# Squaring the attention tile before gating it, in a two-layer fp32 decoder on one core

## The edit

In step V ScalarE now squares pv first. VectorE's gate product waits for that square (semaphore la_sq) and no longer for the matmul; the gate product, and no longer the square, releases pv. VectorE adds the square to sumsq right behind the gate product, before it forms act_lo. ScalarE's wait ahead of the gate's sigmoid goes by the new meaning of pv_done. The wait for the context reload no longer asks for the last additions. The same instructions run in the same number.

```diff
--- before.py
+++ after.py
@@ -230,8 +230,8 @@
         sx_nm, sx_exp, sx_sm, sx_rc, sx_pn = (sem(n) for n in ("sx_nm", "sx_exp", "sx_sm", "sx_rc", "sx_pn"))
         lf_sum, lf_pe, lf_v, lf_a, lf_hi, lf_lo = (sem(n) for n in
             ("lf_sum", "lf_pe", "lf_v", "lf_a", "lf_hi", "lf_lo"))
-        y_zero, la_sg, la_gt, la_sqa, la_gfhi, la_gflo = (
-            sem(n) for n in ("y_zero", "la_sg", "la_gt", "la_sqa", "la_gfhi", "la_gflo"))
+        y_zero, la_sg, la_sq, la_sqa, la_gfhi, la_gflo = (
+            sem(n) for n in ("y_zero", "la_sg", "la_sq", "la_sqa", "la_gfhi", "la_gflo"))
         la_ss, la_v, la_a, la_y = sem("la_ss"), sem("la_v"), sem("la_a"), sem("la_y")
         pads_zero, pad_ready, on_done, lx_pn = (sem(n) for n in ("pads_zero", "pad_ready", "on_done", "lx_pn"))
         kr_full, kr_hi, kr_lo, kx_ready, lx_max, lx_nm, lx_exp, lx_rc, lx_on = (sem(n) for n in
@@ -353,7 +353,6 @@
             for s in range(NSLOT):
                 load(s, SLOT["l1x"][s], a["l1x_w"][s])
             sp.wait_ge(la_gflo, HG * B)
-            sp.wait_ge(la_sqa, HG * B + 2)
             for c in range(KC):
                 load_ctx(1, c)
             for s in range(2):
@@ -905,6 +904,7 @@
                 act.activation(WH[:, s, :], RAW[:, s, :], ACT.Copy).then_inc(w_hi[s], 1)
 
             act.sem_inc(lx_exp, 2)
+            act.sem_inc(la_sq, 1)
 
             act.wait_ge(consts_in, 16 * len(CONSTS))
             act.activation(CE[:], DC[:], ACT.Exp, scale=-1.0).then_inc(ce_ready, 1)
@@ -1004,7 +1004,6 @@
 
             layer_norm(3)
             act.wait_ge(y_zero, 2)
-            act.wait_ge(pv_done, PV["l1a"] + 1)
 
             def l1a_half(now, before):
                 for kind, n in L1A_STEPS:
@@ -1023,8 +1022,7 @@
                         m, bank = nth(PJ["l1a"], i, 20, hf * 10 + n)
                         act.wait_ge(pj_full, m + 1)
                         if n in (4, 5):
-                            if not isinstance(i, int) or i or hf:
-                                act.wait_ge(la_gt, i * B + hf * HB)
+                            act.wait_ge(pv_done, i * B + (PV["l1a"] + hf * HB + 1))
                             act.activation(G[:, n - 4, :], pj[bank][:], ACT.Sigmoid).then_inc(la_sg, 1)
                         else:
                             x = n if n < 4 else n - 2
@@ -1035,11 +1033,12 @@
                             weight_hi(slot, i + (SLOT["l1a"][slot] + 1))
                     elif kind == "V":
                         bank = n % 2
-                        act.wait_ge(la_gt, t + 1)
+                        act.wait_ge(pv_full, t + (PV["l1a"] + 1))
+                        act.wait_ge(la_sqa, t + 1)
+                        act.activation(SQT[bank], pv[:, 0:256], ACT.Square).then_inc(la_sq, 1)
+                        act.wait_ge(pv_done, t + (PV["l1a"] + 2))
                         act.wait_ge(ou_full, t + OU["l1a"])
                         act.activation(tile_b(AH), GT[bank], ACT.Copy).then_inc(la_gfhi, 1)
-                        act.wait_ge(la_sqa, t + 1)
-                        act.activation(SQT[bank], pv[:, 0:256], ACT.Square).then_inc(pv_done, 1)
 
             halves(act, HG, l1a_half)
             act.wait_ge(la_v, 1)
@@ -1431,14 +1430,13 @@
                         decayed(i, hf, 1)
                     elif kind == "V":
                         bank, b = n % 2, hf * HB + n
-                        dve.wait_ge(pv_full, t + (PV["l1a"] + 1))
+                        dve.wait_ge(la_sq, t + 2)
                         dve.tensor_tensor(GT[bank].rearrange("p (h s) -> p h s", h=2),
                                           pv[:, 0:256].rearrange("p (h s) -> p h s", h=2),
-                                          G[:, :, n * S:(n + 1) * S], ALU.mult).then_inc(la_gt, 1)
+                                          G[:, :, n * S:(n + 1) * S], ALU.mult).then_inc(pv_done, 1)
+                        dve.tensor_tensor(SQ[:, b, :], SQ[:, b, :], SQT[bank], ALU.add).then_inc(la_sqa, 1)
                         dve.wait_ge(la_gfhi, t + 1)
                         dve.tensor_tensor(tile_b(AL), GT[bank], f32(tile_b(AH)), ALU.subtract).then_inc(la_gflo, 1)
-                        dve.wait_ge(pv_done, t + (PV["l1a"] + 2))
-                        dve.tensor_tensor(SQ[:, b, :], SQ[:, b, :], SQT[bank], ALU.add).then_inc(la_sqa, 1)
                     else:
                         m, bank = nth(OU["l1a"], i, B, hf * HB + n)
                         add_output(m, bank, Y[:, hf * HB + n, :])
```

## The program it belongs to

```python
h, d = 32, 128
qkv = silu(hidden @ qkv_w.T)                  # q, k, v of 32 heads of 128
scores = einsum('bhnd,bhmd->bhnm', q, k) * decay[h]      # decay: causal, per head
attn = einsum('bhnm,bhmd->bhnd', scores, v)   # then (b, s, h*d)
xf = attn * rsqrt(mean(attn * attn, axis=-1) + 1e-5)     # over all 32 heads
gate = sigmoid(hidden @ gate_w.T)
return (gate * norm_w * xf) @ out_w.T
```

## Where the time went without the edit

| | before |
|---|---|
| time, median of 3 runs (lowest to highest) | 2623.05 us (2622.04 to 2632.02) |
| profiled execution: its time / its span | 2622.04 us / 2620.3 us |
| PE busy / mean granted clock | 2468.7 us (94%) / 0.97 |
| DVE, ACT, POOL busy | 1306.9 us (50%), 932.6 us (36%), 744.5 us (28%) |
| chain of waits: PE's share | 86% |
| from 1500 to 2300 us, mean of one: L1435 (gate product) | 419 ns |
| the same for L1040 (copy) / L1042 (square) | 417 ns / 367 ns |
| the same for L1439 (act_lo) / L1441 (addition to sumsq) | 663 ns / 417 ns |

### Its profile

How to read it: one execution, slowest core, us unless ns; L and a number is a source line. 1 busy time by engine, 2 the same in 40 slices (tenths; PEclk the granted TensorE clock), 3 DMA queues, 4 the chain that set the end, 5 groups by cost and what they waited for, 6 DMA issues and landing times.

```text
span 2620.3 us, 39586 instructions
## 1 busy us (share of the span) xinstructions
PE 2468.7 (94%) x13387; PEld 2095.4 (80%) x13387; DVE 1306.9 (50%) x2988; ACT 932.6 (36%) x2492; POOL 744.5 (28%) x440
## 2 busy tenths in 40 slices
PE   5999899999999999977899999999999999868997
PEld 3788788888888888856688888888888888756665
DVE  6445444444444444464444444444444444476674
ACT  2111344444444444421233333333333333216672
POOL 4245432222222232211311211211211111136670
PEclk9999899999999999988899999999999999978998
DMA  3110221112111111101111111111111111010000
GB/s 110 57 48 24 89 81 48 64 48 76 52 64 48 62 66 48 66 6 43 41 43 42 42 42 42 42 42 46 56 50 51 42 42 42 10 47 1 1 0 33
DMA packets 37552, 121.59 MB, mean 46 GB/s; under 512 B 4984, under 2 KB 7416, under 8 KB 37504
## 3 DMA queue, kind: packets, MB, share of 16 engines
q1 hardware_dynamic: 37504, 120.97, 13.3%
HBM read 118.86 MB, written 2.10 MB: 46 GB/s over the span
## 4 chain that ended last, share of the span: by engine, by line
PE 86%; DVE 7%; issue 3%; POOL 3%; ACT 2%; SPq 0%; DMA 0%; POOLq 0%; DVEq 0%; ACTq 0%
PE pj L502 18%; PE pj L503 18%; PE pj L504 18%; PE ou L502 7%; PE ou L504 6%; PE ou L503 6%; PE pv L742 2%; PE sc L633 2%; PE sc L733 2%; PE pv L649 2%; DVE probs L1163 2%; PE tp L640 1%; PE tp L819 1%; POOL probs L485 1%; POOL w_lo L386 1%
## 5 line engine op out<-in xcount | busy, mean ns | idle before, releaser
L378 POOL TENSOR_TENSOR w_lo<-raw,w_hi 128x1024 fp32r<-128x1024 f32 x144 | 344.0, 2389 | 1443.8 <-ACT w_hi L905 1443.8
L502 PE MATMUL pj<-xt_hi,w_hi 128*128 128x512 f32 (+2 forms) x1296 | 519.3, 401 | 9.4 <-DVE act_lo L1120 3.8
L503 PE MATMUL pj<-xt_lo,w_hi 128*128 128x512 f32 (+2 forms) x1296 | 502.5, 388 | 0.0
L504 PE MATMUL pj<-xt_hi,w_lo 128*128 128x512 f32 (+2 forms) x1296 | 501.8, 387 | 0.0
L502 PE MATMUL ou<-w_hi,act_hi 128*128 128x512 f32 x684 | 276.5, 404 | 17.2 <-DVE act_lo L1439 6.9
L502 PEld LDWEIGHTS pj<-xt_hi,w_hi 128*128 128x128 f32 x1296 | 246.8, 190 | 55.7 <-issue 5.6
L504 PEld LDWEIGHTS pj<-xt_hi,w_lo 128*128 128x128 f32 x1296 | 245.7, 190 | 49.9
L503 PEld LDWEIGHTS pj<-xt_lo,w_hi 128*128 128x128 f32 x1296 | 246.9, 190 | 41.7
L1126 DVE TENSOR_TENSOR x<-x,ou 128x512 f32<-128x512 f32 (+1 forms) x200 | 136.3, 685 | 284.6 <-PE ou L504 284.6
L504 PE MATMUL ou<-w_hi,act_lo 128*128 128x512 f32 x684 | 269.2, 394 | 0.0
L503 PE MATMUL ou<-w_lo,act_hi 128*128 128x512 f32 x684 | 268.6, 393 | 0.0
(11 more groups left out here) (246 smaller groups left out, 4918.4 us busy)
## 6 DMA issues: line engine op xcount, KB each, us to landing
raw<-in_l1a_w SPq DMA_DIRECT2D x80, 512.0 KB, 3.6
raw<-in_l0x_w SPq DMA_DIRECT2D x64, 512.0 KB, 3.8
side<-in_side SPq DMA_DIRECT2D x32, 512.0 KB, 4.2
raw<-in_ffn_w SPq DMA_DIRECT2D x15, 512.0 KB, 3.3
side<-in_ctx_t SPq DMA_DIRECT2D x8, 512.0 KB, 3.3
raw<-in_l1x_w SPq DMA_DIRECT2D x7, 512.0 KB, 4.0
raw<-in_l0f_w SPq DMA_DIRECT2D x6, 512.0 KB, 4.1
raw<-in_taylor_w SPq DMA_DIRECT2D x5, 512.0 KB, 7.1
```

The lines of the kernel that those rows point to most:

```text
L378: pool.tensor_tensor(WL[:, s, :], RAW[:, s, :], f32(WH[:, s, :]), ALU.subtract).then_inc(w_ready[s], 1)
L502: pe.matmul(out, wh, xh, start=first, stop=False)
L503: pe.matmul(out, wh, xl, start=False, stop=False)
L504: return pe.matmul(out, wl, xh, start=False, stop=last)
```

## Timing with the edit

| | before | after |
|---|---|---|
| median (lowest to highest) | 2622.22 us (2617.96 to 2632.02), 10 runs | 2636.47 us (2634.88 to 2638.24), 10 runs |
| profiled execution: its time / its span | 2622.04 / 2620.3 us | 2634.9 / 2633.1 us |
| PE's share of the chain of waits | 86% | 82% |
| DVE's share of it | 7% | 9% |

What follows compares the result with a forecast made beforehand. TensorE was taken to bound the second layer's linear attention, waiting there only for act_lo. Held tiles, 32 x 0.33 = 10.6 us, plus the tail, 4 x 0.39 = 1.6 us, gave +12 us: 2635 us, range 2624 to 2642 us.

Steps and rivals of the forecast that it cites:

- The main cause: Two tiles per group beside GpSimd's w_lo: the addition, both inputs in SBUF, is held in act_lo's stead; act_lo ends 0.33 us later.
- The size of one stop: Held tiles of the attention: act_lo starts at about 1811.74, where the addition started; 32 tiles x 0.33 us = 10.6 us.
- The square ahead of the product: Second layer's attention: the product starts one square and two hand-overs later, 0.39 us, free in ordinary tiles with 0.74 us slack.
- The rival: Unheld attention tiles: longer hand-overs use up their slack; 0.1 us for each of 96 gives 2645 us; slower overall had chance 0.38.
- The earlier release of the pv bank: Second layer's attention: releasing the pv bank earlier gives nothing, because TensorE never waited for it.
- The tail: Last four attention tiles, where no projection hides the chain: 4 x 0.39 us = 1.6 us more.
- The sum: Whole kernel: 10.6 us from held tiles plus 1.6 us from the tail, +12 us, 2635 us or +0.46%.

## Afterwards

### Why the prediction was right, and where it was off

**The main cause.** The prediction said that the addition to sumsq (the sum of squares), placed ahead of act_lo, would be held in the two tiles of each group that run beside GpSimd's w_lo, because both its inputs lie in SBUF, and that act_lo, for which TensorE waits, would start behind it. That is what costs most of the loss. The additions went from 417 to 737 ns in the mean (up to 1.74 us), act_lo started behind them, and thirty stops of TensorE's weight loads grew from 0.34 to 0.68 us, which made the attention's body, all of it but the last four tiles, 10.2 us longer (970.8 to 981.0 us). With the addition put back behind act_lo the body took 970.7 us and the kernel 2626.2 us. With the order of the change kept but the square written to PSUM the additions took 0.41 us, the body 970.5 us, and the kernel 2625.2 us. The kernel before took 2620.7 us beside these two; the change took 2636.5 us, and the kernel before 2622.2 us beside it. By the ratios to the kernel before, 1.0053 for the change and 1.0015 with the addition put back, the addition's place costs 0.38%, or 10 us of 14.

**The size of one stop.** Predicted was 0.33 us more for each of 32 tiles, 10.6 us, since act_lo would start where the addition had started. Thirty stops grew by 0.34 us and the last group's two by 0.33 us, 10.9 us in all, and the body by 10.2 us. So a stop that exists already costs nearly in full what it grows by. The first 0.34 us of it are cheaper: with 7/8 of GpSimd's work in these tiles left out, the kernel before lost 10.2 us of stops and its body only 7.2 us.

**The square ahead of the product.** Predicted was a delay of 0.39 us, without cost where a projection hides the chain, since an ordinary tile had 0.74 us to spare. The delay was 0.34 us, and no new stop appeared. Beside GpSimd the delay vanishes too: with the addition last, act_lo began later and took 1.02 us instead of 1.33, ending 0.29 us behind GpSimd all the same. The rival, that hand-overs would use up the slack of the other 96 tiles, did not come true: with GpSimd's work cut in both kernels, the one with the square first had a body only 1.3 us longer, and 0.6 us of that lie in the group that wasn't cut.

**The earlier release of the pv bank.** Predicted was no gain, because TensorE didn't wait for it. None was seen: in neither profile does a weight load of the attention's body wait for that bank.

**The tail.** This term was mis-sized. Forecast were 0.39 us for each of the last four tiles, which no projection hides, 1.6 us in all. TensorE's idle time there grew by 1.4 us, from 6.9 to 8.3 us, but the tail by 6.3 us, from 22.9 to 29.2. The other 4.9 us are matmuls that ran slower, above all the last output product and the 32 small matmuls behind it: they ran at a granted clock of about 0.50 where it had been 1.00, and the small ones alone took 6.8 us, not 3.6. The forecast had no term for the clock. Nor does all of the 1.4 us come from the square. The first of the four tiles runs beside GpSimd, and its stop grew from 2.48 to 2.82 us by the held addition: with the addition put back, or with the square in PSUM, it was 2.48 us again. The three other stops grew by the square, from 1.43, 1.43 and 1.58 us to 1.84 each, and were 1.83 or 1.84 us in all four kernels that square first. Those four had tails of 26.3 to 29.2 us, and the two with the square behind had 21.9 and 22.9. That the longer waits bring the lower clock with them is what the profiles suggest, but it wasn't isolated: with GpSimd's work cut, the square first and the stops as long, the small matmuls still took only 3.9 us.

**The sum.** Predicted were 12 us more and 2635 us; measured were 14 us more and 2636.5 us. That the two are so near is in part luck: in the profiled executions body and tail grew by 16.5 us, and the unchanged stretches took 3.7 us less (1.9 and 1.8), which is scatter between executions. The prediction gave a change of less than half a per cent a chance of 0.57 and a slower kernel 0.38. Measured were 0.53%, with an interval of 0.43 to 0.62% that lies on both sides of that bound, so the runs don't decide it.

### What to carry to other kernels

Before an operation of VectorE is moved ahead of one that TensorE waits for, look at what GpSimd is doing in those tiles, and at where the inputs lie: here an addition with two inputs in SBUF was held until GpSimd's instruction had ended (1.66 us instead of 0.41), and what stood behind it in the queue was held with it. Of two operations that would both be held, the one that the critical engine waits for goes first; or the other gets an input in PSUM, which here took 1.66 us to 0.41. A delay ahead of a held operation cost nothing here as long as it began before GpSimd was done (0.3 us later, the same end); an operation put between the held one and the critical one cost the 0.34 us that it moved the critical one by, nearly in full. And look at the stretches in which the critical engine already waits: there the same delays can go with a lower granted clock, which here was 4.9 us of 6.3.

### What the runs showed of the hardware

- The held VectorE operation, whichever it was, ended 0.27 to 0.29 us behind GpSimd's, in all 33 held tiles of each of the four kernels whose GpSimd work wasn't cut: at 1811.82 after 1811.54 us (act_lo, before), 1815.04 after 1814.76 (the addition, after), 1816.46 after 1816.17 (act_lo, with the addition last). It made no difference that it had begun from 0.94 to 1.70 us behind GpSimd's start. GpSimd's w_lo instructions of 128x1024 in the attention did not grow: they took 2.34 to 2.41 us, whichever operation was held.
- A stop of 0.34 us in the row of the weight load costs TensorE less than that: 30 of them removed shortened the body by 7.2 us, 0.24 us each. In the matmul rows of the kernel before, the last matmul of the projection and the second of the output product start 0.63 us apart at a stop (1811.65, 1812.28) and 0.46 us apart without one (1816.39, 1816.85), 0.17 us more. At a stop of 0.69 us in the kernel after they start 0.99 us apart (1814.85, 1815.84).
- In the tail, where matmuls alternate with stops of 1.4 to 2.8 us, the same instructions ran at either clock from one profile to the next: the 32 small matmuls took 3.6 us at a granted clock of 1.00 in the kernel before and 6.8 us at 0.50 in the kernel after, and 3.9, 4.4, 6.8 and 6.8 us in the profiles of the other four kernels.
